# A layer norm, MoE and attention block: layer norm's power by chunk, waits per operand, a four-product router, and half of the routing moved

## The diff under test

The power that gives layer norm's rstd is done once per 128-token chunk. gate(n) waits for `w_hi` first and for x's low part and `w_lo` only ahead of the products that read them. The router's products with the high part of x take both halves of its weights in one pass of 32 columns, and VectorE adds the two halves; `ea`, which was formed from PSUM, is now formed from `lg` in SBUF. On VectorE the low half of pair 3 and hidden(1) now stand ahead of the second half of the routing. Eight warm-up products stand ahead of the transposes for ten, and one between them for none.

```diff
-WARM_UP, WARM_MID, WARM_END = 10, 0, 2
+WARM_UP, WARM_MID, WARM_END = 8, 1, 2
...
             def split(dst, n, k):
                 w = n % W_RING
                 for b in range(2):
-                    last = product(dst[:, b * T:(b + 1) * T], w_hi[:, w, k, b, :], w_lo[:, w, k, b, :], x2)
+                    out, hi, lo = dst[:, b * T:(b + 1) * T], w_hi[:, w, k, b, :], w_lo[:, w, k, b, :]
+                    nc.tensor.matmul(out, hi, x2[:, 0, :], start=True, stop=False)
+                    if n == 0 and k == 0 and b == 0:
+                        pe.wait_ge(s_xlo, CH)
+                    nc.tensor.matmul(out, hi, x2[:, 1, :], start=False, stop=False)
+                    if k == 0 and b == 0:
+                        wait_lo(pe, n, 1)
+                    last = nc.tensor.matmul(out, lo, x2[:, 0, :], start=False, stop=True)
                 return last
             def gate(n):
...
                 if n == 0:
-                    pe.wait_ge(s_xlo, CH)
-                wait_lo(pe, n, 1)
+                    pe.wait_ge(s_xhi, CH)
+                pe.wait_ge(s_whi, hi_count(n) - len(pieces(n)) + 1)
                 split(gate_ps[n % GATE_RING], n, 0).then_inc(s_gate, 1)
...
             def router():
                 pe.wait_ge(s_rt, 1)
                 for j in range(CH):
-                    last = product(misc[:, j * E:(j + 1) * E], x2[:, 0, half(j)], x2[:, 1, half(j)], rt2)
+                    parts = misc[:, 2 * j * E:2 * (j + 1) * E]
+                    nc.tensor.matmul(parts, x2[:, 0, half(j)], rt2.rearrange("p s e -> p (s e)"), start=True, stop=False)
+                    last = nc.tensor.matmul(parts[:, 0:E], x2[:, 1, half(j)], rt2[:, 0, :], start=False, stop=True)
                 last.then_inc(s_logit, 1)
...
-            rstd_of(0, CH)
+            for j in range(CH):
+                rstd_of(j, j + 1)
...
             def routing():
                 dve.wait_ge(s_logit, 1)
-                logits = misc[:, 0:CH * E].rearrange("p (j e) -> p j e", e=E)
-                for j in range(CH):
-                    nc.vector.max(top8[:, j, :], logits[:, j, :])
-                step(nc.vector.tensor_copy(lg[:, :, :], logits))
-
-                nc.vector.scalar_tensor_tensor(out=ea[:, :, :], in0=logits, scalar=-1.0,
+                parts = misc[:, 0:2 * CH * E].rearrange("p (j s e) -> p j s e", s=2, e=E)
+                step(nc.vector.tensor_copy(lg[:, :, :], parts[:, :, 0, :]))
+                step(nc.vector.tensor_tensor(lg[:, :, :], lg[:, :, :], parts[:, :, 1, :], ALU.add))
+                for j in range(CH):
+                    last = nc.vector.max(top8[:, j, :], lg[:, j, :])
+                step(last)
+
+                nc.vector.scalar_tensor_tensor(out=ea[:, :, :], in0=lg[:, :, :], scalar=-1.0,
                                                in1=top8[:, :, 0:1].broadcast_to([P, CH, E]),
                                                op0=ALU.add, op1=ALU.subtract).then_inc(s_lmax, 1)
...
                 step(nc.vector.tensor_tensor(lr[:, :, :], lr[:, :, :], lg[:, :, :], ALU.not_equal))
+
                 hidden(0)
+                split_lo(dve, DVE_LO[1])
+                hidden(1)
                 dve.wait_ge(s_lexp, 1)
                 dve.wait_ge(s_lmax, 1)
                 step(nc.vector.tensor_tensor(ea[:, :, :], ea[:, :, :], ex[:, :, :], ALU.subtract))
...
-            dve.wait_ge(s_rstd, 1)
             for j in range(CH):
+                dve.wait_ge(s_rstd, j + 1)
                 nc.vector.tensor_scalar(xn[:, j, :], x_sb[:, j, :], mv[:, j, 0:1], rstd[:, j:j + 1],
                                         ALU.subtract, ALU.mult).then_inc(s_ln, 1)
...
-            for c in range(AHEAD):
-                if not lo_on_pool(c):
-                    split_lo(dve, c)
+            split_lo(dve, DVE_LO[0])
             routing()
             for n in range(PAIRS):
                 for m in downs_after(n - 1):
                     if m < E:
                         weigh_own(m)
-                if n > 0:
+                if n > 1:
                     hidden(n)
-                for c in ahead(n):
-                    if not lo_on_pool(c):
-                        split_lo(dve, c)
```

More of the change, by code:

```diff
@@ L235, in _ @@
         def _(pe):
[L236 to L240, removed]
             def split(dst, n, k):
@@ L510, in _ @@
                     rstd_of(CH, LT)
-                    pool.wait_ge(s_rstd, 2)
+                    pool.wait_ge(s_rstd, CH + 1)
                     step(nc.gpsimd.tensor_tensor(r2[:, :], mv[:, :, 1], rstd[:, :], ALU.mult))
```

## What the kernel has to compute

```python
xn = _layernorm(x, axis=-1)                       # x: 4 x 512 x 128
s = _L0_attn_ref(xn, norm_w, norm_b, qkv_w, qkv_b, proj_w, proj_b)
# inside _L0_ffn_ref, 16 experts, F = 352, TOP_K = 8:
logits = x @ router_w.T
topk_vals, topk_idx = jax.lax.top_k(logits, TOP_K)
topk_w = jax.nn.softmax(topk_vals, axis=-1)
dense_w = jnp.zeros((T, E), dtype=x.dtype).at[jnp.arange(T)[:, None], topk_idx].add(topk_w)
g = jnp.einsum('th,efh->etf', x, gate_w)
u = jnp.einsum('th,efh->etf', x, up_w)
h = jax.nn.silu(g) * u
out_e = jnp.einsum('etf,ehf->eth', h, down_w)
out = jnp.einsum('te,eth->th', dense_w, out_e)
# the block:
x = x + s * _silu(out)
```

## The kernel as it stood

| | |
|---|---|
| Time, median of 3 (lowest, highest) | 70.74 us (70.5, 71.21) |
| Profiled execution: its own time, its span | 70.04 us, 68.3 us |
| Span of the cores, granted clock | 67.5 to 68.3 us, 0.996 to 1.000 |
| Busy: TensorE, VectorE, ScalarE, GpSimd | 63.1, 43.0, 29.8, 38.8 us |
| Chain that ended last | TensorE 76%, DMA 8%, VectorE 8% |
| TensorE busy in 12:15, in 15:20, in 20:30 us | 2.71 of 3.00, 5.00 of 5.00, 10.00 of 10.00 us |
| Routing on VectorE: first half begins, second half begins | 8.50 us, 11.10 us |
| hidden(0) on VectorE | 10.49 us, takes 0.69 us |

### Profiler output for the unedited kernel

One profiled execution on the slowest core, in us unless ns is written; L12 is line 12 of the kernel. 1 busy time (PEld: TensorE's weight loads), 2 busy tenths in 40 slices (PEclk: granted clock), 3 DMA queues, 4 the chain that ended last, 5 costly groups with the idle time before them and its releaser, 6 DMA issues.

```text
span 68.3 us, 1457 instructions; the slowest of 8 cores (67.5 to 68.3 us)
## 1 busy us (share of the span) xinstructions
PE 63.1 (92%) x508; PEld 61.3 (90%) x508; DVE 43.0 (63%) x122; ACT 29.8 (44%) x61; POOL 38.8 (57%) x45
## 2 busy tenths in 40 slices
PE   3995999899999999999999999999999999999920
PEld 3994999799999999999989988999998999999910
DVE  1146899996644659668996666786999544340330
ACT  0706466692463276326834823475333335030110
POOL 5144361599535087989960998179406789808000
PEclk9999999999999999999999999999999999999999
DMA  0858999999988999999982000000000000000011
GB/s 0 170 113 229 259 332 292 288 349 298 158 101 253 290 333 353 328 337 355 345 315 102 5 0 0 0 0 0 10 0 0 5 0 10 0 0 0 0 38 38
DMA packets 5015, 9.74 MB, mean 143 GB/s; under 512 B 656, under 2 KB 2192, under 8 KB 5008
## 3 DMA queue, kind: packets, MB, share of 16 engines
q1 hardware_dynamic: 4720, 9.57, 47.2%
q10 hardware_dynamic: 288, 0.07, 0.5%
HBM read 9.51 MB, written 0.13 MB: 141 GB/s over the span
## 4 chain that ended last, share of the span: by engine, by line
PE 76%; DMA 8%; DVE 8%; issue 2%; SPq 2%; ACT 1%
PE psum L271 20%; PE psum L238 15%; PE psum L239 13%; PE psum L240 13%; PE psum L286 8%; DMA stage<-w_all 8%; DVE w_lo L185 2%; PE psum L334 2%; DVE lr L581 2%; PE psum L352 1%; PE psum L280 1%; PE psum L361 1%; PE psum L311 1%; SPq L216 1%; SPq L217 1%
## 5 line engine op out<-in xcount | busy, mean ns | idle before, releaser
L185 POOL TENSOR_TENSOR w_lo<-stage,w_hi 128x512 fp32r<-128x512 f32 (+1 forms) x21 | 26.0, 1253 | 14.6 <-ACT w_hi L415 14.5
L238 PE MATMUL psum<-x,w_hi 128*128 128x256 f32 x88 | 26.8, 304 | 0.6 <-POOL w_lo L185 0.4
L240 PE MATMUL psum<-x,w_lo 128*128 128x256 f32 x88 | 24.8, 282 | 0.0
L239 PE MATMUL psum<-x,w_hi 128*128 128x256 f32 x88 | 24.8, 282 | 0.0
L545 DVE TENSOR_TENSOR h<-s_buf,psum 128x512 f32<-128x512 f32 x22 | 15.0, 686 | 11.1 <-PE psum L240 9.9
L421 ACT ACTIVATE s_buf<-psum 128x512 f32<-128x512 f32 x22 | 13.1, 596 | 19.5 <-PE psum L240 19.5
L238 PEld LDWEIGHTS psum<-x,w_hi 128*128 128x128 f32 x88 | 16.7, 190 | 1.3 <-DVE x L615 0.5
L271 PE MATMUL psum<-stage,h 128*128 128x128 f32 x128 | 16.9, 275 | 0.0
L239 PEld LDWEIGHTS psum<-x,w_hi 128*128 128x128 f32 x88 | 16.8, 191 | 0.0
L240 PEld LDWEIGHTS psum<-x,w_lo 128*128 128x128 f32 x88 | 16.7, 190 | 0.0
L415 ACT CAST w_hi<-stage 128x512 fp32r<-128x512 f32 (+1 forms) x24 | 13.5, 581 | 6.9 <-DMA stage<-w_all 6.9
(11 more groups left out here) (106 smaller groups left out, 42.9 us busy)
## 6 DMA issues: line engine op xcount, KB each, us to landing
stage<-w_all SPq DMA_DIRECT2D x20, 384.0 KB, 14.9
stage<-w_all SPq DMA_DIRECT2D x2, 256.0 KB, 5.5
col_sb<-columns SPq DMA_DIRECT2D x1, 322.0 KB, 10.2
stage<-w_all SPq DMA_DIRECT2D x2, 128.0 KB, 4.2
x_sb<-x SPq DMA_DIRECT2D x1, 128.0 KB, 10.3
bqk_bc<-bias_row SPq DMA_DIRECT2D x1, 128.0 KB, 12.8
xT_sb<-xT SPq DMA_DIRECT2D x1, 128.0 KB, 14.5
outT<-yT SPq DMA_DIRECT2D x2, 64.0 KB, 1.6
```

The source lines that it names most:

```text
L185: eng.tensor_tensor(cut(w_lo, c % W_RING, piece), cut(stage, c, piece), cut(w_hi, c % W_RING, piece).bitcast(F32), ALU.subtract).then_inc( ...
L238: nc.tensor.matmul(dst, hi, pair[:, 0, :], start=True, stop=False)
L239: nc.tensor.matmul(dst, hi, pair[:, 1, :], start=False, stop=False)
L240: return nc.tensor.matmul(dst, lo, pair[:, 0, :], start=False, stop=True)
```

## On the chip

Run time went up by 1.7%.

The changed kernel took 72.08 us (median of 5, 71.86 to 75.84) beside 70.97 us for the kernel before in the same comparison. The ratio is 1.0174, 95% interval [1.0106, 1.0243]: slower, by 1.1 us between the medians and 1.2 us by the ratio. Every ratio in this document leaves out executions more than 1.5% above the fastest of their kernel, here the one of 75.84 us, in which the slowest core had a granted clock of 0.948. The profiled execution took 71.98 us; its slowest core spans 70.2 us, for 68.3 us before.

What follows compares the result with a forecast made beforehand. TensorE, without a hole from about 13.4 us, was taken as the bound; only its start and new stalls count. A 0.9 us loss from held routing steps gave 70.7 + 0.9 = 71.6 us, range 70.1 to 72.4.

Steps and rivals of the forecast that it cites:

- TensorE is full from 13.4 us, so a stall there stays to the end: TensorE's products: no hole from about 13.4 us on, so time moves only by its start and by new stalls.
- The second half of the routing, moved behind hidden(1), meets GpSimd's subtractions; three of its products are held: VectorE from near 12.85 us: three SBUF tensor-tensor steps held, hidden(2) ends near 17.8 us, up(4) 1.3 us late.
- The allowance for steps that slip into holes, 0.9 us in place of 1.3: VectorE's second routing half: fewer collisions with GpSimd, as some steps may slip into holes; loss put at 0.9 us.
- hidden(0) does not move: VectorE, first routing half: hidden(0) stays behind the not-equal step, which ended at 10.46 us with GpSimd's w_lo; up(2) waits for it.
- The start of up(0) some 0.3 us earlier, gate(3) some 0.4 us earlier: TensorE: earlier gate(0) and two fewer router products bring up(0) 0.3 us forward; earlier w_lo(3) and hidden(1) bring gate(3) 0.4 us.
- The order as the whole cost: VectorE: the only loss counted, 0.9 us, comes from the second routing half now starting after hidden(1).
- The power by chunk brings nothing: Layer norm's power: two by chunk end near 1.0 us, so the second chunk's normalised rows come when they did.

## Looking back

### Why the direction, the cause and the size held, and where the forecast missed

The kernel became 1.7% slower (72.08 us; ratio 1.0174 [1.0106, 1.0243]) because small VectorE steps that read two operands from SBUF were moved beside GpSimd's 1.3 us subtractions and waited there for these to end. The operand shows it: with the new order kept and two small tiles moved to PSUM, the same steps took 0.2 us instead of about 1 us beside a GpSimd that was busy from 12.87 to 16.67 us, and the kernel was level with the old one, ratio 1.0 [0.9949, 1.0051]. That ratio rests on five of ten executions; four others took 71.08 to 71.64 us, for 70.21 us of the old kernel on that chip, and what slowed them is not shown.

- **TensorE is full from 13.4 us, so a stall there stays to the end.** It held: on every core of the changed kernel the span is the end of hidden(2) plus 51.6 to 52.0 us.
- **The second half of the routing, moved behind hidden(1), meets GpSimd's subtractions; three of its products are held.** The mechanism held, the count on three cores only. Two steps are held on every core and three on the three slowest; they take 0.8 to 1.2 us each for 0.2 before. The forecast counted three steps with two SBUF operands, but there are four: it left out the product of the exponential and the mask, which was the third one held on two of the slow cores. The first subtraction, which it expected to be held, was held on one core alone, as GpSimd's three subtractions began at 13.09 to 13.66 us and not at 12.70. The forecast put hidden(2) near 17.8 us; it ended at 16.3 to 18.3. up(4) was to be 1.3 us late; it was 1.83 us late on the slowest core. The order put alone on the old kernel gave 71.39 us, ratio 1.0165.
- **The allowance for steps that slip into holes, 0.9 us in place of 1.3.** Too generous by a little: the time that counts is that of the slowest of eight cores, and three cores of the profile met three held steps. Measured were 1.1 to 1.2 us. On the slowest core the first products also ran slowly, so up(4) would have come some 0.8 us late without the hold. That the loss needs no such start is shown by the changed kernel with ten warm-up products ahead of the transposes: up(0) started by 8.27 us on every core, and the ratio was 1.0208.
- **hidden(0) does not move.** This step was wrong. On the slowest cores of the two profiles it went from 10.49 to 10.94 us, on others to 11.28. The forecast watched only the not-equal step, held until GpSimd ended; the change also made the maximum subtraction, which stands ahead of it, read both operands from SBUF. Where it is held, on five cores with 0.48 to 1.33 us for the step, the match-replace and not-equal steps are left to run behind the release. On core 3 it took 1.33 us:

```profile
9.40 1.33 DVE L581 SCALAR_TENSOR_TENSOR ea<-lg,top 128x32 f32<-128x32 f32 x1
```

On the slowest core it was hardly held (0.24 us); there the routing began at 9.42 us for 8.50, behind products that ran slowly.

- **The start of up(0) some 0.3 us earlier, gate(3) some 0.4 us earlier.** up(0) came at 7.34 to 8.31 us on six cores, 7.94 in the mean for 8.26 over the eight cores before, as forecast; on the two others it came at 9.23 and 9.29 us, and one of these was the slowest. gate(3) did not gain: it came at 12.87 to 14.17 for 12.64 to 13.40. On three cores up(2), which stands ahead of it, waited 0.40 to 0.55 us for the later hidden(0). With the order alone moved on the old kernel, gate(3) did come 0.4 us earlier in the mean (12.76 for 13.14).
- **The order as the whole cost.** This was implied, and it holds only for the change as it stands. With the order alone put back the kernel still took 71.56 us, ratio 1.0188 [1.0141, 1.0235]. With the logits kept in PSUM as well, so that the first half could not be held either, it took 69.79 us, ratio 0.9885 [0.9773, 0.9998]. So the change has two places at which the same hold strikes. With the new order the second half makes the loss, and the first half's hold costs little: it was still there (1.06 us for the maximum subtraction on the slowest core) in the kernel with two tiles in PSUM that was level with the old one. With the old order the first half's hold pushes the last routing product or the pair 3 subtraction behind GpSimd's next block, and that makes a loss as large. That they do not add is read from the ratios (1.0165 for the one, 1.0188 for the other, 1.0174 for both).
- **The power by chunk brings nothing.** Its premise held: two powers of one column took 1.09 us together, 0.71 us as one of two columns before. Its effect was not tried by itself.

The warm-up is not the cause: with ten products ahead of the transposes, as before, the changed kernel took 71.81 us, ratio 1.0208 [1.0144, 1.0272].

The Trainium skill, "SBUF — State Buffer", section "Who interferes with whom", says that a VectorE instruction with two SBUF inputs contends with a GpSimd instruction that reads SBUF, while one with at most one SBUF input does not (outside certain fast modes), and that the one that issues later fully blocks. These traces agree: the steps took 0.8 to 1.3 us with both inputs in SBUF and 0.2 us with one in PSUM, beside the same GpSimd work.

What stays open is how the loss in the run with the order put back divides between the held operand and the router's added copy and add. On the old kernel that operand alone gave 0.996 [0.9819, 1.0101], from two of four executions; the two others took 71.46 and 71.59 us.

### What to carry to other kernels

Before a chain of small VectorE steps is moved, read what GpSimd does in its new place: a 0.2 us step with two SBUF operands can cost up to a whole GpSimd instruction (1.3 us here), and a dependent chain can pay once per step. Count every such step, also the one that looks independent. Keep one operand of each such step in PSUM if there is room, and count the worst of the cores, as a step that clears a block by some hundredths of a microsecond on one core misses it on another. When undoing the suspected part does not bring the time back, look for the same mechanism at a second place before dropping it.

### What was not expected of the hardware

A gap of hundredths of a microsecond decides one microsecond: with the order put back, the last routing product that started at 12.63 us, ahead of GpSimd's block at 12.67, took 0.19 us, and the one that started at 13.10, behind the block at 13.09, took 1.31 us.

On a few cores the first products of TensorE ran at little more than half their pace while the granted clock read 1.00. Windows of the changed kernel, core 4: busy time and instructions of TensorE, its weight loads, VectorE, ScalarE and GpSimd, then the granted clock, the DMA share and GB/s:

```profile
7.00:9.00 2.00, 2.00 (x12) 2.00 (x11) 1.68 (x5) 1.54 (x5) 0.74 (x1) 1.00 0.95 271
```

The timeline of its products in that stretch:

```profile
7.46 0.41 PE L243 MATMUL psum<-x,w_hi 128*128 128x256 f32 x1
7.67 0.41 PE L246 MATMUL psum<-x,w_lo 128*128 128x256 f32 x1
7.88 0.41 PE L240 MATMUL psum<-x,w_hi 128*128 128x256 f32 x1
```

They start 0.21 us apart, for 0.12 us later on. It lasted past 8 us on cores 4 and 6 of this profile, and on cores 1 and 2 of the one with the logits in PSUM; all four had eight warm-up products, and no core with ten showed it so late. In the latter profile these two cores span 69.3 and 68.5 us, the other six 67.2 to 67.8, so it may cost 1 to 2 us where nothing else delays the core (estimate from these spans). On core 4 of the changed kernel it did not delay the second half of the routing: VectorE had finished hidden(0) and then waited 0.59 us for a cast that waited for its DMA. But gate(4) came 0.8 us late there, and that was hidden only because up(4) waited longer still for `h`. Why it struck these cores was not tried, nor whether it is what slowed the four executions of 71.08 to 71.64 us.
